# Tridiagonalization in a graph network kernel: the next column from z, u.z and u.r from a TensorE call

## What was changed

The squared norm no longer comes from products on VectorE (`xx`) and a TensorE sum of its own: it is read from the call with `x` stationary, which now also spans the columns `x` and `e`. The sums over partitions that the next `x` needs, formerly of products `Qp` against ones, come from a call with `u` stationary and `z`, `r` as columns, one call per tile, summed in PSUM. The next `x` is formed from `-z/tau` and a multiple of `u`, so `p`, `zz` and `zzm` no longer feed it. `keep_warm` calls become 3 (lone) or 1 (wide) after the product with `A`, from 6 or 3, and 2 after the sums, from 3. The signs of some kept values are turned, the last step (k = 255) is left out, `x` gets a tiny lift of 1e-11, and the reciprocal square root of the degrees, computed once, gets one Newton step. The core of the diff:

```diff
-                        for j in range(PANEL):
+                        for j in steps_of(first, blk):
                             k = blk * PANEL + (first + j)
                             w = 2 * j
-                            lead = w if LEAD else PC
-                            at = PC + w - lead
-
-                            def x_dots():
-                                pe.wait_ge(h_x, k + 1)
-                                if j:
-                                    for t in tiles:
-                                        last = mm(dots[:, 0, 0:at], R[:, t, XC:EC].broadcast_to([P, P]), R[:, t, lead:PC + w],
-                                                  start=(t == tiles[0]), stop=(t == tiles[-1]))
-                                    last.then_inc(h_D, 1)
-
-                            def squares():
-                                pe.wait_ge(h_xx, k + 1)
-                                mm(pS[:, own], ones, xx[:, own], start=True, stop=True).then_inc(h_s, 1)
-
+
+                            pe.wait_ge(h_e, k + 1)
                             if j:
-                                pe.wait_ge(h_e, k + 1)
                                 pe.wait_ge(h_p, k)
                                 heads = tiles if j == PANEL - 1 else tiles[0:1]
                                 for t in heads:
-                                    mm(dots[:, 1, at - w:at], R[:, t, EC:PC].broadcast_to([P, P]), R[:, t, PC:PC + w],
+                                    mm(dots[:, 1, P - w:P], R[:, t, EC:PC].broadcast_to([P, P]), R[:, t, PC:PC + w],
                                        start=(t == heads[0]), stop=(t == heads[-1]))
 
-                            pe.wait_ge(h_e, k + 1)
-                            squares()
-                            x_dots()
+                            pe.wait_ge(h_x, k + 1)
+                            for t in tiles:
+                                last = mm(dots[:, 0, 0:P], R[:, t, XC:EC].broadcast_to([P, P]), R[:, t, w:PC + w],
+                                          start=(t == tiles[0]), stop=(t == tiles[-1]))
+                            last.then_inc(h_D, 1)
...
-                            keep_warm(6 if lone else 3)
-
-                            pe.wait_ge(h_q, k + 1)
-                            mm(pG[:, own], ones, Qp[:, own], start=True, stop=True).then_inc(h_g, 1)
-                            keep_warm(3 if lone else 3)
-
-                        pe.wait_ge(h_p, blk * PANEL + (first + PANEL))
-                        pe.wait_ge(h_w, blk * PANEL + (first + PANEL))
-                        pe.wait_ge(h_pe, blk * PANEL + (first + PANEL))
+                            keep_warm(3 if lone else 1)
+
+                            pe.wait_ge(h_u, k + 1)
+                            pe.wait_ge(h_r, k + 1)
+                            for t in tiles:
+                                last = mm(pG[:, 0:2], R[:, t, PC + w + 1:PC + w + 2].broadcast_to([P, P]), zr[:, t, :],
+                                          start=(t == tiles[0]), stop=(t == tiles[-1]))
+                            last.then_inc(h_g, 1)
+                            keep_warm(2)
...
-                            A_(nrm[:, :], n2, ACT.Sqrt, bias=tiny[:, :]).then_inc(h_nrm, 1)
-                            A_(half_n2[:, :], n2, ACT.Copy, scale=0.5).then_inc(h_half, 1)
+                            A_(nrm[:, :], n2, ACT.Sqrt).then_inc(h_nrm, 1)
 
                             act.wait_ge(h_u, k + 1)
+                            A_(Pe[:, here, w:w + 1], u_col, ACT.Copy).then_inc(h_pe, 1)
                             act.wait_ge(h_z, k + 1)
                             A_(R[:, here, EC:PC], unit[:, here, slice(k + 2, k + 2 + 1)], ACT.Copy).then_inc(h_e, 1)
-                            act.wait_ge(h_b, k + 1)
-                            A_(nbeta[:, :], beta, ACT.Copy, scale=-1.0).then_inc(h_nb, 1)
-                            A_(kept[:, slice(k, k + 1), :], stat[:, :].unsqueeze(1), ACT.Copy)
-                            A_(V[:, here, slice(k, k + 1)], u_col, ACT.Copy)
-                            A_(Pe[:, here, 2 * j:2 * j + 1], u_col, ACT.Copy).then_inc(h_pe, 1)
-
+                            A_(V[:, here, slice(k, k + 1)], u_col, ACT.Copy).then_inc(h_pe, 1)
...
+                            tau, nbeta = kept[:, k, 0:1], kept[:, k, 1:2]
                             below_h = later[:, here, slice(k + 1, k + 1 + 1)].rearrange("p t o -> p (t o)")
+                            next_e = unit[:, here, slice(k + 2, k + 2 + 1)].rearrange("p t o -> p (t o)")
 
                             def scaled(dst, src, scalar, plus, op=ALU.add):
                                 return v.scalar_tensor_tensor(dst, src, scalar, plus, ALU.mult, op)
 
-                            def correction():
-                                dve.wait_ge(h_pe, k)
+                            dve.wait_ge(h_D, k + 1)
+                            v.tensor_copy(nx[:, :], dots[:, 0, XC - w:PC - w]).then_inc(h_n2, 1)
+                            if j:
+                                dve.wait_ge(h_pe, 2 * k)
                                 dve.wait_ge(h_w, k)
-                                dve.wait_ge(h_D, blk * (PANEL - 1) + (first // PANEL * (PANEL - 1) + j))
-                                return ch.mark(v.tensor_tensor(Ec[:, here, :, 0:w], Pe[:, here, 0:w].unsqueeze(2).broadcast_to([P, nt, 2, w]),
-                                                               dots[:, 0:2, at - w:at].unsqueeze(1).broadcast_to([P, nt, 2, w]), ALU.mult))
-
-                            dve.wait_ge(h_s, k + 1)
-                            v.tensor_reduce(nx[:, :], pS[:, own].rearrange(by_sum, c=2), AX.X, ALU.add).then_inc(h_n2, 1)
+                                i_E = ch.mark(v.tensor_tensor(Ec[:, here, :, 0:w], Pe[:, here, 0:w].unsqueeze(2).broadcast_to([P, nt, 2, w]),
+                                                              dots[:, 0:2, P - w:P].unsqueeze(1).broadcast_to([P, nt, 2, w]), ALU.mult))
                             dve.wait_ge(h_n2, k + 1)
                             i_sgn = ch.mark(v.tensor_scalar(sgn[:, :], x0, 0.0, 0.5, ALU.is_ge, ALU.subtract))
+                            if j:
+                                ch.reach(i_E)
+                                i_C = ch.mark(v.tensor_reduce(Cc[:, here, :], Ec[:, here, :, 0:w], AX.X, ALU.add))
                             ch.reach(i_sgn)
                             i_n2s = ch.mark(v.tensor_tensor(n2s[:, :], n2, sgn[:, :], ALU.mult))
-                            if j:
-                                i_E = correction()
+
+                            def take_zr():
+                                dve.wait_ge(h_z, k + 1)
+                                if j:
+                                    ch.reach(i_C)
+                                    return v.tensor_tensor(zr[:, here, :], pZ[:, here, XC:PC], Cc[:, here, :], ALU.add)
+                                return v.tensor_copy(zr[:, here, :], pZ[:, here, XC:PC])
+
+                            if lone:
+                                take_zr().then_inc(h_r, 1)
                             dve.wait_ge(h_nrm, k + 1)
                             i_inv = ch.mark(v.reciprocal(inv[:, :], nrm[:, :]))
                             i_nrms = ch.mark(v.tensor_tensor(nrms[:, :], nrm[:, :], sgn[:, :], ALU.mult))
-                            if j:
-                                ch.reach(i_E)
-                                i_C = ch.mark(v.tensor_reduce(Cc[:, here, :], Ec[:, here, :, 0:w], AX.X, ALU.add))
+                            ch.reach(i_n2s)
                             ch.reach(i_nrms)
                             i_tau = ch.mark(scaled(tau, n2s[:, :], inv[:, :], nrms[:, :]))
-                            dve.wait_ge(h_z, k + 1)
-                            if j:
-                                ch.reach(i_C)
-                                i_zr = ch.mark(v.tensor_tensor(zr[:, here, :], pZ[:, here, XC:PC], Cc[:, here, :], ALU.subtract))
-                            else:
-                                i_zr = ch.mark(v.tensor_copy(zr[:, here, :], pZ[:, here, XC:PC]))
                             ch.reach(i_tau)
                             scaled(u, e, tau, x).then_inc(h_u, 1)
-                            ch.reach(i_zr)
+                            i_om2 = ch.mark(v.scalar_tensor_tensor(om2[:, :], tau, x0, n2, ALU.add, ALU.mult))
+                            i_rtau = ch.mark(v.reciprocal(rtau[:, :], tau))
+                            ch.reach(i_om2)
+                            i_bR = ch.mark(v.reciprocal(bR[:, :], om2[:, :]))
+                            if not lone:
+                                take_zr().then_inc(h_r, 1)
+                            dve.wait_ge(h_r, k + 1)
+                            ch.reach(i_rtau)
+                            i_zs = ch.mark(v.scalar_tensor_tensor(zs[:, here], z, rtau[:, :], below_h, ALU.mult, ALU.mult))
+                            ch.reach(i_bR)
+                            dve.wait_ge(h_u, k + 1)
```

(90 more changed lines are left out.)

53 lines of the change are left out of this document (26 added, 27 removed).

## What the kernel has to compute

```python
def _L1_gnn_ref(features, A, W1, b1, W2, b2):
    deg = jnp.sum(A, axis=0) + jnp.sum(A, axis=1) - jnp.diagonal(A)
    d_inv_sqrt = jnp.where(deg > 0, jax.lax.rsqrt(deg), 0.0)
    L = jnp.diag(deg) - A
    L_norm = d_inv_sqrt[:, None] * L * d_inv_sqrt[None, :]
    _, U = jnp.linalg.eigh(L_norm)
    agg = jnp.einsum('mn,bnd->bmd', U.T, features)
    h = jax.nn.relu(agg @ W1 + b1)
    out = h @ W2 + b2
    return jnp.einsum('nm,bmd->bnd', U, out)
...
x = _layernorm(x + _L0_gnn_ref(x, adj, ...))   # attention
x = _layernorm(x + _L1_gnn_ref(x, adj, ...))   # the layer above
x = _layernorm(x + _L2_gnn_ref(x, adj, ...))   # graph attention
x = _layernorm(x + _L3_gnn_ref(x, adj, ...))   # two graph layers and an LSTM
```

## Where the time went without the edit

| what | value |
|---|---|
| median of 3 executions (lowest to highest) | 2871.02 us (2870.23 to 2872.7) |
| span of the profiled execution | 2869.0 us |
| PE busy (matmul) | 1963.0 us, 68% |
| DVE busy | 2076.7 us, 72% |
| ACT busy | 821.5 us, 29% |
| updates of `A` at the ends of the 16 blocks (line 478), starts | 95.2 to 1111.3 us |

### Profiler output for the unedited kernel

One profiled execution on the slowest core, in us unless ns is written; L12 is line 12 of the kernel. 1 busy time (PEld: TensorE's weight loads), 2 busy tenths in 40 slices (PEclk: granted clock), 3 DMA queues, 4 the chain that ended last, 5 costly groups with the idle time before them and its releaser, 6 DMA issues. The chain is left out here.

```text
span 2869.0 us, 46857 instructions
## 1 busy us (share of the span) xinstructions
PE 1963.0 (68%) x12720; PEld 1716.9 (60%) x12720; DVE 2076.7 (72%) x12407; ACT 821.5 (29%) x3204; POOL 255.2 (9%) x367
## 2 busy tenths in 40 slices
PE   6888888888888885000000221777988989989997
PEld 6888888888888885000000120666777867878776
DVE  6778777788888888998988998675446355354453
ACT  1222222222222223000000000552544544444434
POOL 0000000000000000422222300121001010010010
PEclk9999999999999997555555565888999999999999
DMA  0000000000000001000000000110000000000000
GB/s 26 1 2 1 1 2 1 1 2 1 2 1 2 2 2 50 0 0 1 0 1 1 1 1 0 51 51 23 12 4 15 0 15 15 0 15 15 0 7 7
DMA packets 23058, 23.69 MB, mean 8 GB/s; under 512 B 1584, under 2 KB 19664, under 8 KB 22736
## 3 DMA queue, kind: packets, MB, share of 16 engines
q1 hardware_dynamic: 20304, 13.15, 1.6%
q0 software_dynamic: 2560, 8.39, 0.9%
HBM read 13.15 MB, written 8.39 MB: 8 GB/s over the span
## 5 line engine op out<-in xcount | busy, mean ns | idle before, releaser
L273 PE MATMUL bank<-const 128*128 128x128 f32 x3936 | 526.3, 275 | 0.0
L273 PEld LDWEIGHTS bank<-const 128*128 128x128 f32 x3936 | 482.5, 192 | 0.2
L697 DVE SCALAR_TENSOR_TENSOR q<-rec,nb,q 128x14 f32<-128x14 f32 (+1 forms) x1270 | 276.3, 256 | 0.3
L1440 ACT ACTIVATE gate<-bank,gbias 128x128 f32<-128x128 f32 (+3 forms) x576 | 208.4, 432 | 180.9 <-PE bank L1395 134.2
L693 DVE RECIPROCAL rec<-q 128x14 f32<-128x14 f32 (+1 forms) x1270 | 247.3, 236 | 11.8 <-DVE q L697 1.4
L804 PE MATMUL bank<-tq,const 128*128 128x1 f32 x2 | 0.6, 364 | 367.3 <-DVEq L884 367.3
L804 PEld LDWEIGHTS bank<-tq,const 128*128 128x128 f32 x2 | 0.5, 314 | 367.3 <-DVEq L884 367.3
L348 ACT ACTIVATE nrm<-nx,tiny 128x1 f32<-128x1 f32 x256 | 75.4, 294 | 419.5 <-DVE nx L410 419.5
L295 PE MATMUL bank<-xx,const 128*128 128x128 f32 x512 | 118.3, 313 | 108.2 <-DVE xx L470 104.7
L313 PE MATMUL bank<-R,A 128*128 128x128 f32 x1280 | 186.7, 277 | 4.0 <-DVE A L478 3.6
L1381 PE MATMUL bank<-hcur,WihT 128*128 128x128 f32 (+2 forms) x768 | 182.1, 399 | 0.0
(11 more groups left out here) (369 smaller groups left out, 4699.0 us busy)
## 6 DMA issues: line engine op xcount, KB each, us to landing
xnext<-in_x SPq DMA_DIRECT2D x16, 256.0 KB, 3.4
x_scratch<-x1out POOLq DMA_DIRECT2D x16, 256.0 KB, 3.6
xin<-x_scratch SPq DMA_DIRECT2D x16, 256.0 KB, 2.7
out<-yout POOLq DMA_DIRECT2D x16, 256.0 KB, 2.8
const<-in_consts SPq DMA_DIRECT2D x1, 1495.5 KB, 6.2
adjN<-in_adj SPq DMA_DIRECT2D x1, 256.0 KB, 6.7
wqkv<-in_L_gnn_Wqkv SPq DMA_DIRECT2D x1, 192.0 KB, 7.4
W<-in_L_gnn_W SPq DMA_DIRECT2D x2, 64.0 KB, 3.0
```

What stands on the lines that cost most here:

```text
L273: mm(banks[7][:, 0, 0:P], ones, ident1, start=True, stop=True)
L697: done[side] = ch.mark(v.scalar_tensor_tensor(q[:, r, 0:points], rec[:, side, 0:points], nb2[:, max(r, r + side):max(r, r + side) + 1], q[ ...
L1440: A_(gate[g][k][:, 0:width_], fl(banks[4 * g + k])[:, 0:width_], ACT.Tanh if k == G_ else ACT.Sigmoid, bias=gbias[:, (p - 1) * GATES + k:( ...
```

## A guess before measuring

The loop from one x to the next was taken as the bound: 51 us from 128 wide steps, 89 us from 127 lone steps and 4 us for the step left out make 144 us, so 2727 us, range 2675 to 2790.

## Measured

Change in run time: -2.9%.

| | before | after |
|---|---|---|
| median of 4 executions each (lowest to highest) | 2870.8 us (2870.23 to 2872.7) | 2786.88 us (2777.99 to 2795.83) |
| ratio, 95% interval | | 0.9705 [0.9678, 0.9732] |
| span of the profiled execution | 2869.0 us | 2778.0 us |
| PE busy | 1963.0 us | 1777.5 us |
| DVE busy | 2076.7 us | 2056.6 us |

The account below looks back on a forecast made before the run.

Parts of the forecast that it names:

- A closed loop and no engine's share bounds the stage: Tridiagonalization: the loop from one x to the next sets the time; TensorE and VectorE wait for each other, at full clock.
- Wide steps, 0.4 us each, 51 us: 128 wide steps: 0.45 us gained from tau to x, none from x to tau, 0.05 taken off; 51 us.
- Lone steps, tau to the next column, 15 instructions to 11, 0.5 us: Lone step, tau to x: 11 VectorE instructions left of 15, about 0.13 us each; 1.95 to about 1.45 us.
- Lone steps, column to tau, 0.25 us: Lone step, x to tau: the products xx go, about 0.3 us, two issue steps of 0.13; gain 0.25 us.
- The clock as the unlikely way to end slower: Fewer TensorE calls might halve the clock: about 0.5 us a step more, near 2950 us; chance of slower 0.05.
- TensorE's order takes back 0.05 us a step: Each step: keep_warm and the call with e precede the call with x, and p comes late; 0.05 us off the gain.

## Afterwards

### Why the prediction was right in direction and range, and its gain too large by 60 us

The kernel went from 2870.8 to 2786.88 us, 84 us less; the forecast was 144 us less, 2727 us, in a range of 2675 to 2790 that held the result by 3 us (two of the four executions lay above it). The main cause of the gain: in the loop from one column `x` to the next, the stretch from the scalar `tau` to the next column on VectorE fell from 2.22 to 1.70 us in a wide step (both tiles of `A`) and from 1.95 to 1.56 us in a lone step (one tile), since the chain through `beta`, `p`, `zz` and `zzm` is gone; the old norm's products and call went as well. In the wide step 0.22 us of it is a wait that went: `u` started 0.48 us behind `tau` before, since the instruction that forms `z` and `r` from TensorE's product stood between them and waited, and 0.26 us after (medians). Two things took back about 71 us: a TensorE clock that fell to half in stretches (about 25 us: 2786.88 to 2762.07 us with the clock held), and an order on VectorE that exposes waits between dependent instructions (46 us more: 2716.12 us with the clock held and the waits filled). Neither had a term in the sum, so that the range held is in part luck: with both out of the way the change is worth 156 us, more than the forecast.

- **A closed loop and no engine's share bounds the stage.** Right. 185.5 us of TensorE's busy time went and the kernel gained 84 us; adding records where TensorE was idle made it faster.
- **Wide steps, 0.4 us each, 51 us.** Right in size: 4.25 to 3.75 us, 60 us. From `tau` to the next column it gained 0.5 us where 0.45 was forecast, and from the column to `tau` nothing, as forecast (2.07 to 2.05 us, medians). What the new norm is worth there was wrong all the same. Alone in the kernel before, it shortened wide steps from 4.25 to 3.97 us, because the product with `A` then ends sooner: `z` and `r` started 0.19 us behind `tau` and not 0.39 us. With the new column alone, in the old order, wide steps took 3.79 us and `z` was still waited for (0.34 us).
- **Lone steps, tau to the next column, 15 instructions to 11, 0.5 us.** Mis-sized: 0.39 us. The count was taken times 0.13 us, which was the mean over the old stretch, where the starts lie 0.07 to 0.26 us apart. Those of the new stretch lie 0.12 to 0.14 us apart, but for one pair: `u` needs `tau`, stands right behind it and starts 0.26 us later. One such wait is the missing 0.11 us. Leaving one more instruction out of this stretch, the lift of 1e-11, saved 0.02 us a lone step and nothing measurable in a wide one, because it had filled a wait: the next one started 0.24 us behind its operand's instruction either way.
- **Lone steps, column to tau, 0.25 us.** This step failed: 1.99 to 1.98 us. The norm did arrive 0.19 us sooner (1.13 to 0.94 us behind `x`), but `tau` came 0.21 us later behind it, since the change puts the forming of `z` and `r` in front of the norm's reciprocal and the reduction `Cc` in front of `n2s`, the norm times its sign. The square root too became shorter, 0.20 us from 0.29 us, and that was lost with it. The diff showed that order and the sum did not count it. With `z` and `r` formed between `tau` and `u`, where VectorE waited anyway and where the kernel before had them, lone steps went from 3.57 to 3.37 us, wide steps from 3.75 to 3.63 us, and the kernel took 2734.53 us.
- **The clock as the unlikely way to end slower.** It was not unlikely but partial, and the sum had no term for it. The granted clock of the lone phase was 0.90 instead of 1.00, in stretches at half clock (1.2 GHz of 2.4) that mostly began at the ends of blocks; a lone step took 3.95 us in one and 3.57 us out of it (medians), and the 15 steps that hold a block end took 103.3 us in sum instead of 94.1. With more idle-time calls and nothing else changed the clock held, the block ends took 94.1 us again and the kernel 2762.07 us with a spread of 3 us instead of 18: the clock cost about 25 us by the medians, 16 us between the two profiled executions. The price named, 0.5 us a step more than in the kernel before, was too high: with no keep_warm calls in the lone steps the clock was 0.50 there, the steps took 3.99 us against 3.92 before the change, and the kernel 2834.79 us. Against the changed kernel's own 3.57 us half clock cost 0.42 us, near the 0.5; what the forecast left out is that the change's gain stays. Nor does its sum come out: 0.5 us in 255 steps is 128 us, so near 3000 us and not 2950. The Trainium skill, page "TensorE: Matmul & The Clock Gate", section "What's actually happening", gives the clock two levels, set by how busy the engine has been; the stretches of the trace are at 0.50 or 1.00 and agree.
- **TensorE's order takes back 0.05 us a step.** Too small in the wide steps and too large in the lone ones. The call with `e` waits for `p` and stands in front of the call with `x`, whose weight load starts 0.41 us behind the start of `x`; with `p` formed one instruction earlier it started at 0.28 us. That made the way from the column to `tau` 0.15 us shorter in a wide step and left it as it was in a lone one, where VectorE's own instructions behind `x` then held up the norm. The move itself put `zx`, which `x` needs, directly in front of `x` and cost 0.14 to 0.15 us there, so the kernel did not gain by it (wide steps 3.62 from 3.63 us, lone steps 3.49 from 3.37 us).

What the parts are worth: the norm alone took 65 us off the kernel before (2806.13 us), the new column alone in the old order 103 us (2769.03 us), 168 us if they added up; both together, at full clock and with the waits filled, took 156 us off (2716.12 us, ratio 0.9454 [0.9441, 0.9467]). The change as made got 84 us, and 111 us with its clock held (2762.07 us). Why the half-clock stretches begin at block ends, and in which execution they do, was not settled; in two other runs the wide phase had 46 us of them with its instructions unchanged, where the changed kernel's profiled execution had 7 us.

### What to carry to other kernels

In a loop of tiny instructions on one engine, write down for each one what it needs and how far back that was started: here a pair of neighbours cost two steps of pace, and an instruction set between them cost nothing, so look at the order before counting instructions. When a change removes calls from TensorE, size the calls that keep its clock anew from the idle stretches of the new trace, and look at the clock when the spread has grown (here 2.5 to 18 us, and 3 us with the clock held). A part tried alone inherits the order of the program around it; check that before reading its time as the part's worth.

### What the runs showed of the hardware that I had not expected

- Independent VectorE instructions on one or two elements a partition started 0.12 to 0.14 us apart although each took 0.21 us (those of 0.14 to 0.16 us, as `inv` and `nrms`, 0.07 to 0.08 us apart), and dependent neighbours with a wait mostly 0.24 to 0.27 us apart. The Trainium skill, page "VectorE: DVE Perf Modes", section "The DRAIN you can't avoid", says that leaving semaphores out between chained operations saves nothing, which no run here tried, and its section "Rules for kernel authors" says to "Minimize op *count*, not sems". For these small instructions the runs bear that out only in part. Four instructions fewer between `tau` and the next column took 0.39 us off a lone step; but removing one that stood in a wait saved 4 us of an expected 28, and moving one into a wait, with the count unchanged, saved 52 us (2786.88 to 2734.53 us), part of it through the clock; between two kernels that both held the clock it was 36 us (2762.07 to 2725.57 us).
- Where the clock is lost differs with the execution: the wide phase, with the same instructions, ran at 0.99 in the changed kernel, with 7 us at half clock, and had 46 us at half clock in both runs that changed only the keep_warm calls of the lone steps, which come after it.
- Half clock costs a latency-bound step little: 0.42 us of 3.57 us, with every TensorE call in it at half speed and no keep_warm calls.
